# Layer 1's attention: eight of a step's ten probability blocks transposed on TensorE, two by DMA

### What does this kernel compute?

```python
def local_attention(q, k, v):            # 8 heads of 64, windows of 512
    bk, bv = (look_around(bk), look_around(bv))      # the window before, and its own
    sim = jnp.einsum('bhwid,bhwjd->bhwij', bq, bk)
    mask = (i < j) | (i > j + WINDOW) | (j == -1)
    sim = jnp.where(mask, -jnp.finfo(sim.dtype).max, sim)
    attn = jax.nn.softmax(sim, axis=-1)
    out = jnp.einsum('bhwij,bhwjd->bhwid', attn, bv)
...
def _layer(x, wqkv, qs, ksc, wo, lg, lb, w1, b1, w2, b2):
    h = shift_token(x)
    ...
    o = local_attention(q, k, v)
    x = x + o @ wo
    h = shift_token(x)
    ...                                   # layer norm
    a, g = jnp.split(h @ w1 + b1, 2, axis=-1)
    x = x + (a * jax.nn.gelu(g, approximate=False)) @ w2 + b2
    return x
...
xn = _layernorm(x, axis=-1)
s = _L0_attn_ref(xn, ...)                 # x: a linear attention block
g = _silu(_L0_ffn_ref(xn, ...))           # two times _layer
x = x + s * g
```

### What was edited?

In layer 1, from step 16 on, blocks 0 to 3 (first head) and 6 to 9 (second head) of the scaled probabilities are transposed by matmuls with the identity, four into one PSUM bank. These go into the ring of banks 6 and 7. VectorE copies the first head's bank into PT, ScalarE the second's. The DMA still transposes blocks 4 and 5. On TensorE the transposes of step i have the nominal time i + 2.12, the copies i + 2.5. The exponential that writes a PB buffer waits for the transposes that read it, and AV waits for the copies.

```diff
--- before.py
+++ after.py
@@ -142,6 +142,8 @@
         self.plan_stage1()
         self.att, self.bank, self.before, self.nwo, self.nfill = {}, {}, {}, {}, {}
         self.ring_last = {}
+
+        self.npt = [{}, {}]
         for l in range(2):
             self.plan_attention(l)
 
@@ -325,6 +327,9 @@
         assert done == len(units)
         for t, at in ((12, 67.3), (13, 68.3), (14, 70.3), (15, 71.3)):
             pe += [(at, "wo", (t, 0)), (at + 0.15, "wo", (t, 1))]
+        for i in range(64):
+            for u in self.by_pe(l, i):
+                pe.append((i + 2.12 + 0.01 * u, "pt", (i, u)))
         for n in range(12):
             pe.append((64.25 + n, "w1", n))
         pe.sort(key=lambda v: v[0])
@@ -343,6 +348,10 @@
                 nwo[g] = len(nwo)
                 when_wo[g] = tm
                 dve.append((tm + 0.75, "wo_add", g))
+            elif kind == "pt":
+                key, end = ("pt", g), tm + 0.9
+                self.npt[g[1]][l, g[0]] = len(self.npt[g[1]])
+                (act if g[1] else dve).append((g[0] + 2.5, "pt_ev", g))
             elif kind == "fill":
                 key, end = ("fill", g[0]), tm + 1.2
                 if g[1] == 3:
@@ -390,6 +399,17 @@
                        "act": sorted(act, key=key), "pool": sorted(pool, key=key),
                        "sp": sorted(sp, key=key)}
 
+    def by_pe(self, l, i):
+
+        return [0, 1] if l == 1 and i >= 16 else []
+
+    def wait_pt(self, e, name, l, i):
+
+        for u in range(2):
+            n = sum(key <= (l, i) for key in self.npt[u])
+            if n:
+                e.wait_ge(self.S(f"{name}{u}"), n)
+
     def wait_ring(self, e, l, key):
 
         if key is None:
@@ -399,6 +419,8 @@
             e.wait_ge(self.S("ot_ev"), 16 * l + g + 1)
         elif kind == "wo":
             e.wait_ge(self.S("wo_add"), 32 * l + self.nwo[l][g] + 1)
+        elif kind == "pt":
+            e.wait_ge(self.S(f"pt_ev{g[1]}"), self.npt[g[1]][l, g[0]] + 1)
         else:
             e.wait_ge(self.S("so_ev"), 16 * l + self.nfill[l][g] + 1)
 
@@ -1086,6 +1108,7 @@
                 for it in range(4):
                     i = 4 * n + it
                     e.wait_ge(S(f"tp{i % 3}"), 16 * self.tpc(l, i))
+                self.wait_pt(e, "pt_ev", l, 4 * n + 3)
                 self.wait_ring(e, l, self.before[l][("AV", n)])
                 PT = self.PT[n % 2]
                 jts = [0, 1, 2, 3] if w == 0 else [3, 4, 2, 5, 1, 6, 0, 7]
@@ -1109,6 +1132,17 @@
                                      rhs, start=(j == 0), stop=(j == len(jts) - 1),
                                      tile_position=(0, u * 64))
                 m.then_inc(S("a_o"), 1)
+            elif what == "pt":
+                i, u = g
+                e.wait_ge(S("a_norm"), 64 * l + i + 1)
+                self.wait_ring(e, l, self.before[l][("pt", g)])
+                bank = P[:, self.bank[l][("pt", g)], :]
+                for j in range(4):
+                    b = 768 * u + 128 * j
+                    m = e.matmul(bank[:, j * 128:(j + 1) * 128],
+                                 self.PB[i % 3][:, b:b + 128], ident,
+                                 start=(j == 0), stop=(j == 3))
+                m.then_inc(S(f"pt_mm{u}"), 1)
             elif what == "wo":
                 t, hh = g
                 w = t // 4
@@ -1148,6 +1182,12 @@
             else:
                 self.pe_w1_group(e, l, g)
 
+    def evict_pt(self, l, i, u):
+
+        b = (i % 4) * 10 + 6 * u
+        return (self.PT[(i // 4) % 2][:, b:b + 4, :].rearrange("p a b -> p (a b)"),
+                self.P[:, self.bank[l][("pt", (i, u))], :])
+
     def tpc(self, l, i):
 
         per = [22, 21, 21]
@@ -1184,6 +1224,12 @@
                     m = e.tensor_scalar(v, v, self.ARZ[:, s, u:u + 1], None,
                                         op0=ALU.mult)
                 m.then_inc(S("a_norm"), 1)
+            elif what == "pt_ev":
+                i, u = g
+                e.wait_ge(S(f"pt_mm{u}"), self.npt[u][l, i] + 1)
+                e.wait_ge(S("a_o"), 16 * l + i // 4 - 1)
+                dst, src = self.evict_pt(l, i, u)
+                e.tensor_copy(dst, src).then_inc(S(f"pt_ev{u}"), 1)
             elif what == "wo_add":
                 t, hh = g
                 n = 32 * l + self.nwo[l][g]
@@ -1223,6 +1269,7 @@
                 e.wait_ge(S("a_max"), 64 * l + i + 1)
                 if i >= 3 or l == 1:
                     e.wait_ge(S(f"tp{i % 3}"), 16 * (self.tpc(l, i) - 1))
+                    self.wait_pt(e, "pt_mm", *((l, i - 3) if i >= 3 else (l - 1, 63)))
                 if i >= 4:
                     e.wait_ge(S("a_rz"), 64 * l + i - 3)
                 for u in range(2):
@@ -1232,6 +1279,12 @@
                                  bias=self.AM[:, s, u:u + 1],
                                  accum_out=self.AZ[:, s, u:u + 1]
                                  ).then_inc(S("a_exp"), 1)
+            elif what == "pt_ev":
+                i, u = g
+                e.wait_ge(S(f"pt_mm{u}"), self.npt[u][l, i] + 1)
+                e.wait_ge(S("a_o"), 16 * l + i // 4 - 1)
+                dst, src = self.evict_pt(l, i, u)
+                e.activation(dst, src, AF.Identity).then_inc(S(f"pt_ev{u}"), 1)
             elif what == "ot":
                 n = g
                 w, hp = n // 4, n % 4
@@ -1284,8 +1337,10 @@
                 e.wait_ge(S("a_norm"), 64 * l + i + 1)
                 if n >= 2 and it == 0:
                     e.wait_ge(S("a_o"), 16 * l + n - 1)
-                e.dma_start_transpose(out=self.PT[n % 2][:, it * 10:it * 10 + nb, :],
-                                      in_=self.PB[i % 3][:, 0:nb * 128]
+
+                lo, hi = {0: (0, nb), 1: (0, 6), 2: (4, 6)}[len(self.by_pe(l, i))]
+                e.dma_start_transpose(out=self.PT[n % 2][:, it * 10 + lo:it * 10 + hi, :],
+                                      in_=self.PB[i % 3][:, lo * 128:hi * 128]
                                       ).then_inc(S(f"tp{i % 3}"), 16)
             else:
                 t = g
```

### Where does the old version spend its time?

One profiled execution on the slowest core, in us unless ns is written; L12 is line 12 of the kernel. 1 busy time (PEld: TensorE's weight loads), 2 busy tenths in 40 slices (PEclk: granted clock), 3 DMA queues, 4 the chain that ended last, 5 costly groups with the idle time before them and its releaser, 6 DMA issues.

```text
span 2269.5 us, 29209 instructions; the slowest of 8 cores (2255.3 to 2269.5 us)
## 1 busy us (share of the span) xinstructions
PE 2028.1 (89%) x9744; PEld 877.1 (39%) x9744; DVE 916.9 (40%) x1529; ACT 710.7 (31%) x1259; POOL 453.7 (20%) x739
## 2 busy tenths in 40 slices
PE   4999999999999887779999999995556799999998
PEld 1333444444443333234444444441222344444443
DVE  3413457922222476632222223445677432222334
ACT  2321124333333465532121211113554421212212
POOL 3312400010000022224110131100133341100453
PEclk9999999999999999889999999996677799999999
DMA  8643804573305698876741445553999748520464
GB/s 161 124 56 51 218 20 60 90 93 38 39 10 114 139 211 194 173 162 105 109 66 24 96 132 123 116 112 59 174 189 205 173 96 118 75 33 10 176 222 176
DMA packets 409833, 257.76 MB, mean 114 GB/s; under 512 B 291092, under 2 KB 369174, under 8 KB 409688
## 3 DMA queue, kind: packets, MB, share of 16 engines
q1 hardware_dynamic: 321864, 183.78, 34.1%
q0 software_dynamic: 87824, 72.12, 21.7%
HBM read 199.75 MB, written 50.34 MB: 110 GB/s over the span
## 4 chain that ended last, share of the span: by engine, by line
PE 74%; DMA 9%; issue 5%; DVE 4%; ACT 3%; POOL 2%; SPq 2%; DVEq 0%; ACTq 0%; POOLq 0%
PE P L1454 24%; PE P L1563 14%; PE P L950 10%; DMA PT<-PB 6%; PE P L660 5%; PE P L633 4%; PE P L1141 4%; PE P L1587 3%; PE P L845 2%; DMA NTT<-NB 2%; PE P L857 1%; ACT Y L1269 1%; ACT PB L1230 1%; DVE AM L1172 1%; SPq L1287 1%
## 5 line engine op out<-in xcount | busy, mean ns | idle before, releaser
L1454 PE MATMUL P<-NTT,W 128*128 128x512 bf16 x2752 | 600.3, 381 | 6.7 <-POOL NTT L1327 4.0
L1454 PEld LDWEIGHTS P<-NTT,W 128*128 128x128 bf16 x2752 | 269.6, 98 | 334.6 <-issue 14.0
L1563 PE MATMUL P<-W,PR 128*128 128x512 bf16 (+1 forms) x1408 | 318.1, 380 | 0.0
L1488 DVE SCALAR_TENSOR_TENSOR PR<-P,CF,GE 128x512 bf16<-128x512 f32 (+1 forms) x176 | 131.7, 750 | 449.4 <-ACT GE L1471 441.7
L1471 ACT ACTIVATE GE<-P,CF 128x512 bf16<-128x512 f32 x168 | 115.5, 689 | 446.1 <-PE P L1454 446.1
L1230 ACT ACTIVATE PB<-P,AM 128x640 bf16<-128x640 f32 (+4 forms) x256 | 183.9, 724 | 196.4 <-DVE ARZ L1180 101.2
L950 PE MATMUL P<-NTT,WH 128*128 128x512 bf16 x1024 | 221.2, 379 | 0.8 <-ACT V L877 0.8
L1172 DVE TENSOR_REDUCE AM<-P 128x2 f32<-128x1280 f32 (+4 forms) x128 | 168.9, 1320 | 130.5 <-PE P L1051 69.9
L1563 PEld LDWEIGHTS P<-W,PR 128*128 128x128 bf16 (+1 forms) x1408 | 133.3, 98 | 185.3 <-issue 38.4
L950 PEld LDWEIGHTS P<-NTT,WH 128*128 128x128 bf16 x1024 | 100.1, 98 | 121.9 <-issue 1.3
L1327 POOL TENSOR_SCALAR NTT<-NTT,CF 128x128 bf16<-128x128 bf16 x256 | 113.2, 455 | 164.3 <-DMA NTT<-Y 164.3
(11 more groups left out here) (161 smaller groups left out, 2157.3 us busy)
## 6 DMA issues: line engine op xcount, KB each, us to landing
W<-w1ag POOLq DMA_DIRECT2D x42, 512.0 KB, 8.0
X<-x SPq DMA_DIRECT2D x32, 512.0 KB, 6.2
XR<-XE SPq DMA_DIRECT2D x32, 512.0 KB, 3.5
XG<-XR SPq DMA_DIRECT2D x32, 512.0 KB, 4.6
W<-w2p POOLq DMA_DIRECT2D x22, 512.0 KB, 8.2
X<-x POOLq DMA_DIRECT2D x16, 512.0 KB, 4.6
WH<-whs POOLq DMA_DIRECT2D x16, 512.0 KB, 6.1
SD<-SO SPq DMA_DIRECT2D x32, 256.0 KB, 2.5
```

What stands on the lines that cost most here:

```text
L1454: i = e.matmul(self.P[:, p + j, :], self.W1[m % 7][:, k, j * 128:(j + 1) * 128], self.NTT[:, k, c * 512:(c + 1) * 512], start=(k == 0), st ...
L1488: e.scalar_tensor_tensor(self.PR[c][r, m, :], self.P[r, p, :], self.CF[r, col:col + 1], self.GE[n % 4][r, :], op0=ALU.add, op1=ALU.mult).t ...
L1563: i = e.matmul(self.P[:, b0 + hh, :], self.PR[t // 4][r, m, (t % 4) * 128:(t % 4 + 1) * 128], self.W2[m // 2][r, m % 2, hh * 512:(hh + 1) ...
```

### How long did it take before?

| what | value |
|---|---|
| time, median of 3 runs | 2282.97 us (2282.24 to 2302.26) |
| the profiled execution: its time / its span | 2271.03 / 2269.5 us |
| busy over the span: TensorE, VectorE, ScalarE, GpSimd | 89%, 40%, 31%, 20% |
| 1550 to 1600 us (layer 1, window 0): TensorE, VectorE, ScalarE busy; granted clock; DMA share | 23.76, 30.06, 24.04 us of 50; 0.57; 0.35 |
| 1600 to 1650 us (windows 1 to 3 begin) | 31.29, 36.61, 25.66 us of 50; 0.70; 1.00 |
| 1650 to 1700 us | 28.52, 35.37, 25.93 us of 50; 0.74; 1.05 |
| 1700 to 1750 us | 31.00, 36.63, 27.29 us of 50; 0.70; 1.08 |
| 1800 to 1850 us (the W1 product) | 50.00, 18.69, 15.57 us of 50; 0.95; 0.33 |

### What was expected?

VectorE and slow DMA transposes shared the limit before; bank waits would now stretch steps. The step sum, 257 us against 190, gave up to 67 us slower; 55 was taken: 2338 us, range 2300 to 2375 (8 in 10).

### Faster or slower?

Slower: a run takes 3.3% more time than it did.

| kernel | time, median | ratio to the kernel before |
|---|---|---|
| before | 2282.83 us (2282.24 to 2302.26, 4 runs) | 1 |
| with the change | 2358.36 us (2357.18 to 2589.85, 4 runs) | 1.033 (95% interval 1.0307 to 1.0353) |

The change makes the kernel 3.3% slower, some 75 us.

A forecast was written before the change was run, and what follows sets the result against it.

The forecast's parts named there:

- its sum: Layer 1 attention, steps 16 to 63: 24 x 5.8 + 12 x 6.2 + 12 x 3.6 = 257 us, against 190 before.
- the mechanism: WO or AV product must wait for VectorE's copy out of its PSUM bank, 3.1 us after the step's scores.
- counted this copy as affordable: VectorE's added copy, about 0.65 us, makes its own work about 3.6 us a step, alone saving some 15 us.
- relieved as foreseen: Four fifths of the transposed blocks leave the DMA, so most of the exponential's 48.7 us buffer wait should go.
- Always the bank of head 0's transposes: On TensorE, every WO or AV product takes the PSUM bank that the first head's transposes filled; no separate size.
- the allowance for overlap: Part of the changed steps may overlap better and the clock may rise: 55 us slower taken instead of up to 67.
- The way to the other side: Bank waits mostly fall into idle time, VectorE's work alone sets the step at 3.65 us: kernel at 2269 us.

### Why was the prediction right, and where its sum was off?

The forecast was a slower kernel, 2338 us with 2300 to 2375; it took 2358.4. The range held, the mechanism was the one foreseen, and the centre was 20 us too low.

- **The main cause.** The transposes were put into the two PSUM banks that the WO and attention-value (AV) products use. Of the 36 WO and AV products in the changed steps, 34 take the bank of the first head's transposes, made just before. The copy that empties it stands in VectorE's queue behind the maximum and the scaling, so TensorE stops 2.4 us, and the scores of the next step are behind it in TensorE's queue: 6.66 us a step, where the mean step of before took 4. In the changed kernel TensorE waited 70 us (40.2 + 29.8) for that copy by the trace, 86 with six cases whose first matmul is not in the records. Shown by moving things without changing the work: with the copy placed ahead of the scaling the kernel took 1.020 times the kernel before instead of 1.033 and the step 5.77 instead of 6.66 us; with ScalarE's bank given to the products 1.016; and with 12 steps of double transposes before an AV product 2304.9 us, away from one 2283.5. Loss and wait go together over the runs: by the traces TensorE waited 86 us for a copy in front of a product in the changed kernel, 57 with the copy ahead of the scaling, 51 with ScalarE's bank, 37 and 7 in the pair of 12 double steps, and 2 with the first head alone, and the losses, by the ratios, are 75, 46, 37, 30, 8 and 1 us.
- **Not VectorE's added copy as such.** With the first head's blocks alone on TensorE, and all 48 copies of 0.68 us on VectorE, the kernel ran at 1.0003 of the kernel before. The prediction had counted this copy as affordable, and it was. (It priced it at 0.65 us by VectorE's addition of the same size, which in the trace of before has a mean of 0.68; over 48 steps that is 1 to 2 us.)
- **The DMA was relieved as foreseen, and that was not enough.** The exponential's wait for a buffer that the DMA still reads fell from 48.7 to 2.5 us.
- **"Always the bank of head 0's transposes"** holds for 34 of 36 products. Two WO products, right behind an AV product, take the second head's bank.
- **The steps, one by one.** Foreseen were 6.5 us for a step with WO at the low clock, 7.0 with AV, and 3.6 without a product. From maximum to maximum they took 6.64, 6.96 and 3.00 us on average. The prediction counted 24, 12 and 12 such steps; in the plan two steps hold both products (8.7 us), so 22 have WO alone, 10 AV alone and 14 none. With the tail behind the last maximum (4.9 us) the steps add up to the 277 us of the stretch. The 3.6 us was too high because it spread VectorE's additions and layer-norm work evenly over all steps; most steps without a product hold none of them and took 2.87 us.
- **The term that was mis-sized** is the clock, and with it the allowance for overlap. The sum took the granted clock of before, about 0.7, and so mixed low-clock and full-clock steps: 5.8 us with WO and 6.2 with AV, 257 us in all; then 12 us more were taken off for overlap and a rising clock. The steps took 6.64 and 6.96 us, some 20 and 9 us more over 24 and 12 of them, nothing of the 12 us came, and the lower price of the steps without a product gave 7 back. The clock went down instead, from 0.71 to 0.60 over the stretch, and nearly all WO products ran at the low clock (1.87 us for four matmuls; in the run with 12 double steps before AV such rows also appear at 1.02, the full clock). The low-clock sum, 24 x 6.5 + 12 x 7.0 + 12 x 3.6 = 283 us, would have been the better forecast of 277, in part by luck, since its 3.6 is too high.
- **What the clock fell with** the runs narrow down, although none was made for it. With the same transposes and only VectorE's copy moved ahead, the granted clock of the changed steps was 0.67, and with ScalarE's bank given to the products 0.70, nearly the 0.71 of before; the DMA share was 0.45 and 0.48, near the 0.42 of the changed kernel. So neither the transposes on TensorE nor the lighter DMA explain the 0.60 by themselves; it came with the long stops. How the clock depends on the stops stays open: TensorE was busy 61% of both stretches (119 of 194, 169 of 277 us). The 75 us are thus the stops together with the slower matmuls behind them, and no run separates the two.
- The way to the other side, that bank waits fall into idle time, didn't happen: VectorE's idle time grew by 53 us.

The Trainium skill, "Perfetto Trace Analysis", section "Matmuls", advises rotating independent matmul groups through different PSUM banks so that the emptying of one overlaps the next group's matmuls. The trace agrees by the opposite case: two banks for three groups in most steps left too little overlap, and TensorE stood 2.42 us a time. The Trainium skill, "Perfetto Trace Analysis", section "Identifying Performance Opportunities", says that a gap which repeats on the engine that should be busy can mean too little PSUM for the next tile; here the gap in front of the WO and AV products repeats in three of four steps.

The Trainium skill, "VectorE: DVE Perf Modes", section "The three transpose paths", gives 390 ns for a 128x128 transpose on TensorE and 1309 ns by DMA. In this trace eight in a row took 1.06 us at the low clock and 0.61 at the full one, so 0.08 to 0.13 us each; the measurement decides for blocks in a row. By DMA two blocks took 2.7 us from issue to landing. The transpose was the cheap part; the bank that it fills was the dear one.

### What carries over to other kernels?

Before work is moved to an engine with time to spare, write down which buffer it needs, who empties that buffer, and what stands ahead of the emptying in that engine's queue. Here three or four users of two PSUM banks turned a copy of 0.7 us into a stop of TensorE of 2.4 us, since the copy stood behind other work in its queue. The emptying copy goes ahead of work that nobody waits for, or only as much goes through the shared banks as leaves one free for the next user: with one head's blocks instead of two the loss of 3.3% was gone. And a sum for a loop with new stops is better made at both clock levels than at the mean clock of before: here the mean fell from 0.71 to 0.60, and the steps with a product took 0.8 us more than the sum had for them.

### What was not expected of the hardware?

- The granted clock of the changed steps fell from 0.71 to 0.60 (0.70 to 0.76 and 0.60 to 0.64 over the eight cores) with TensorE busy for 61% of the stretch as before. With the products given ScalarE's bank, the same transposes and a DMA share of 0.48, it was 0.70 to 0.76 again. Which of the two banks a product takes, and so for how long it waits, thus moved TensorE's clock.
- A DMA transpose of 2 blocks of 128x128 took 2.7 us from issue to landing (median, at a DMA share of 0.42), one of 10 blocks 4.8 in the stretch of before (at 1.02); so four fifths fewer blocks save less than half of the latency. SyncE's issue of it took 1.17 us (median) against 1.36.
